# The order of decays and turned pairs in ScalarE's queue of a state-space scan

## The diff under test

ScalarE's queue in the state loop is put in another order. Before it, an iteration held first-half decays of G, first turned pair of G-1, second-half decays of G, second turned pair of G-1. After it, an iteration holds second-half decays of G, first turned pair of G-1, first-half decays of G+1, second turned pair of G-1; the first-half decays of state 1 stand ahead of the loop. No instruction, wait or size is changed.

```diff
--- before.py
+++ after.py
@@ -836,10 +836,13 @@
             for m in range(HALVES):
                 act.wait_ge(s["tail_ok"], m + 1)
                 decays(0, m)
+            decays(1, 0)
             for G in range(1, NS):
-                for m in range(HALVES):
-                    decays(G, m)
-                    turned_outputs(G - 1, m)
+                decays(G, 1)
+                turned_outputs(G - 1, 0)
+                if G + 1 < NS:
+                    decays(G + 1, 0)
+                turned_outputs(G - 1, 1)
             table(act, SILU)
             act.activation(zt.rearrange("p a n -> p (a n)"), zt.rearrange("p a n -> p (a n)"), ACT.Silu)\
                 .then_inc(s["silu_z"], 1)
```

## The program it belongs to

```python
def step(h, inputs):
    d_t, B_t, C_t, u_t = inputs
    dA = jnp.exp(d_t[:, :, None] * A)
    h = h * dA + (d_t * u_t)[:, :, None] * B_t[:, None, :]
    y_t = jnp.einsum('bdn,bn->bd', h, C_t)
    return (h, y_t)
...
_, ys = jax.lax.scan(step, h0, seq)
y = jnp.transpose(ys, (1, 0, 2)) + u * D
y = y * jax.nn.silu(z)
```

## Where the time went without the edit

| what | before |
|---|---|
| median of 3 runs | 574.65 us (574.39 to 576.48) |
| profiled execution, slowest core | 575.65 us, span 573.6 us |
| busy: VectorE, ScalarE, GpSimd, TensorE | 439.6, 341.4, 357.4, 421.6 us |
| decays, ScalarE L816, x128 | 144.0 us busy, mean 1125 ns |
| turned copies, ScalarE L826, x256 | 107.1 us busy, mean 472 ns |
| scans, VectorE L1158, x128 | 181.9 us busy, mean 1421 ns |
| reductions, VectorE L1149, x128 | 77.8 us busy, mean 608 ns; idle before 29.2 us, 28.6 of it until the decays |
| injected inputs, GpSimd L1438, x128 | 248.1 us busy, mean 1959 ns |
| turning, TensorE L532, x512 | 84.1 us busy; idle before 106.5 us, 105.5 of it until a scan |

### One profiled run, no edit

How to read it: one execution, slowest core, us unless ns; L and a number is a source line. 1 busy time by engine, 2 the same in 40 slices (tenths; PEclk the granted TensorE clock), 3 DMA queues, 4 the chain that set the end, 5 groups by cost and what they waited for, 6 DMA issues and landing times. The chain is left out here.

```text
span 573.6 us, 6953 instructions; the slowest of 8 cores (565.6 to 573.6 us)
## 1 busy us (share of the span) xinstructions
PE 421.6 (73%) x1992; PEld 273.0 (48%) x1998; DVE 439.6 (77%) x793; ACT 341.4 (60%) x616; POOL 357.4 (62%) x271
## 2 busy tenths in 40 slices
PE   5989066666666667766666666668996999997986
PEld 3734043333333334333333333335765977656974
DVE  1663988999999998899999999974678746587843
ACT  2116337777777776877777777771366842435841
POOL 2331399988888998888888888833442322342310
PEclk9889569999999998999999999999898899997998
DMA  8701933333333333333332333000520000030000
GB/s 216 180 1 28 294 106 115 112 109 110 111 111 111 110 110 112 110 110 111 110 110 111 111 111 109 1 2 0 203 59 16 1 0 2 2 73 1 1 1 21
DMA packets 15963, 47.45 MB, mean 83 GB/s; under 512 B 2147, under 2 KB 4886, under 8 KB 15542
## 3 DMA queue, kind: packets, MB, share of 16 engines
q1 hardware_dynamic: 15670, 46.56, 25.2%
q0 software_dynamic: 256, 0.46, 0.5%
HBM read 44.80 MB, written 0.57 MB: 79 GB/s over the span
## 5 line engine op out<-in xcount | busy, mean ns | idle before, releaser
L1438 POOL TENSOR_TENSOR arena<-arena 128x836 f32<-128x836 f32 x128 | 248.1, 1959 | 8.7 <-DVE arena L1116 8.7
L1158 DVE TENSOR_TENSOR_SCAN arena<-ps,arena 128x580 f32<-128x580 f32 x128 | 181.9, 1421 | 2.4
L532 PE MATMUL ps<-ident,arena 128*128 128x128 f32 x512 | 84.1, 288 | 106.5 <-DVE arena L1158 105.5
L826 ACT ACTIVATE arena<-ps,arena 128x256 f32<-128x256 f32 x256 | 107.1, 472 | 78.5 <-PE ps L532 78.5
L816 ACT ACTIVATE ps<-arena 128x1024 f32<-128x1024 f32 x128 | 144.0, 1125 | 14.2 <-DVE arena L1110 8.1
L532 PEld LDWEIGHTS ps<-ident,arena 128*128 128x128 f32 x512 | 55.3, 144 | 166.0 <-DVE arena L1158 158.6
L539 PE MATMUL ps<-arena,ident 128*128 128x512 f32 x256 | 133.2, 602 | 0.1
L1149 DVE SCALAR_TENSOR_TENSOR arena<-ps,arena 128x444 f32<-128x444 f32 x128 | 77.8, 608 | 29.2 <-ACT ps L816 28.6
L1447 POOL TENSOR_TENSOR arena<-arena 128x136 f32<-128x136 f32 x64 | 30.7, 480 | 37.7 <-DVE arena L1158 37.7
L1490 POOL TENSOR_TENSOR arena<-arena 128x512 f32<-128x512 f32 x18 | 19.3, 1073 | 44.8 <-DVE arena L1291 41.9
L539 PEld LDWEIGHTS ps<-arena,ident 128*128 128x128 f32 x256 | 39.5, 195 | 0.9 <-ACT arena L826 0.9
(11 more groups left out here) (201 smaller groups left out, 607.6 us busy)
## 6 DMA issues: line engine op xcount, KB each, us to landing
arena<-b_rows SPq DMA_DIRECT2D x64, 512.0 KB, 3.7
arena<-c_rows SPq DMA_DIRECT2D x1, 2176.0 KB, 13.4
arena<-arena SPq DMA_DIRECT2D x4, 512.0 KB, 5.6
first_weights<-in_k_tables SPq DMA_DIRECT2D x1, 1280.0 KB
arena<-in_k_tables SPq DMA_DIRECT2D x1, 1280.0 KB
first_weights<-in_ffn_wqkv SPq DMA_DIRECT2D x1, 768.0 KB
arena<-in_ffn_wqkv SPq DMA_DIRECT2D x1, 768.0 KB
xT<-in_x SPq DMA_DIRECT2D x1, 512.0 KB, 4.7
```

The source lines that it names most:

```text
L532: mm = pe.transpose(bank[:, b * DI + m * P:b * DI + (m + 1) * P], hst[G % STATES][:, m, tokens], ident[:])
L826: o = act.activation(turned_C[n % TURNS][:, b * DI:(b + 1) * DI], bank[:, b * DI:(b + 1) * DI], ACT.Copy, scale=C_cols[:, 2 * k + b, G:G + 1])
L1158: dve.tensor_tensor_scan(hst[G % STATES][:, m, :], decay(m)[:, WARM:], dBu[G % 3][:, m, WARM:], start[:, G % 2, m:m + 1], ALU.mult, ALU.ad ...
L1438: pool.tensor_tensor(dBu[G % 3][:, m, EARLY:], du[:, m, EARLY:], B_row[G % ROWS_B][:, EARLY:], ALU.mult)\
```

## A guess before measuring

VectorE was taken to bound the state loop, its round falling from 4.82 to 4.31 us. Saving 63 x 0.51 = 32 us, less up to 0.7 us given back at the loop's end, gave 542.8 us, range 539.5 to 548.

## Measured

Run time went down by 6.0%.

| what | before | after |
|---|---|---|
| median | 575.57 us (574.39 to 576.97, 4 runs) | 540.49 us (539.74 to 541.23, 4 runs) |
| profiled execution, slowest core | 575.65 us, span 573.6 us | 541.23 us, span 539.1 us |
| first-half scan to second-half reduction, mid-loop | 1.84 us | 1.33 us |
| round of the state loop, mid-loop | 4.82 us | 4.29 us |

The ratio of after to before is 0.9395, 95% interval 0.9366 to 0.9424: 6% faster, 35 us. The forecast was 542.8 us, in a range of 539.5 to 548 us.

A forecast was written before the change was run, and what follows sets the result against it.

The forecast's parts named there:

- VectorE sets the round, and the late decays cost it 0.51 us a state: State loop: VectorE's work fills the 4.82 us round but for the second-half reduction's wait; its chain is 0.51 us too long.
- The second half's decays start early, and the first half's decays still come in time in the slot behind their scan: ScalarE's queue: second-half decays start some 1.5 us earlier; next first-half decays still have about 2 us before they are wanted.
- The round becomes 4.31 us: State loop: with the hole closed and nothing added, VectorE's round becomes 4.82 - 0.51 = 4.31 us.
- ScalarE's work, at most 4.14 us a state, fits under the new round: State loop: two decays of 1.125 us and four copies of 0.472 us, 4.14 us at most, stay under the new round.
- GpSimd at 4.28 us just keeps up and holds a lead: State loop: GpSimd comes next, needing 4.28 us a state back to back, with a lead of injected inputs.
- The milder rival: State loop: GpSimd, with ScalarE and VectorE nearly full, sets a round of 4.4 us, about 548 us; no separate chance given.
- 63 x 0.51 = 32 us: Whole state loop: 0.51 us saved in each of 63 states, 32 us in sum.
- The loop's end gives back up to 0.7 us, and the stages behind are unchanged: Loop's end: state 62's last turned pair and the table load move closer to the last scan, costing up to 0.7 us.
- The strongest way to the other side: State loop: late second turned pair delays TensorE's next turn, then decays; round 4.9 us, about 580 us; slower had chance 0.03.

## Looking back

### Why the prediction was right

The main cause: before the change, ScalarE copied the first turned pair ahead of the second half's decays, and VectorE, the engine that sets the round of the state loop, stood still for those decays in every state. With the new order it never does, and the round falls from 4.82 to 4.29 us; the state loop becomes 35.7 us shorter, and the kernel 35 us (575.57 to 540.49 us).

- *VectorE sets the round, and the late decays cost it 0.51 us a state.* Right. Its reductions waited 28.6 us for decays before and not at all after; from the first-half scan to the second-half reduction 1.84 us became 1.33 us, the number that state 0 had shown before the change.
- *The second half's decays start early, and the first half's decays still come in time in the slot behind their scan.* Right, and both are needed. With only the second half's decays put first and the other decays left behind both turned pairs, the kernel took 556.7 us, since ScalarE stands still 0.81 us for the second turned pair while VectorE's next decays lie behind it. With only the first half's decays put between the turned pairs it took 574.9 us, the time of before (ratio 0.9997, 0.9976 to 1.0019). So the gain is not the sum of the two alone: the first move is worth 19 us by itself, the second nothing by itself and the other 16 us on top of the first.
- *The round becomes 4.31 us.* It became 4.29 us. The missing 0.02 us are about the difference between a reduction that had to wait, 0.62 us, and one that had not, 0.59 us.
- *ScalarE's work, at most 4.14 us a state, fits under the new round.* Right: ScalarE still waits 33.1 us for scans ahead of its decays.
- *GpSimd at 4.28 us just keeps up and holds a lead.* Right, and it was close. With 200 of GpSimd's 836 columns left out, the time did not move (540.5 us); with VectorE's first injected columns left out, which frees 0.35 us a state, it moved only to 539.0 us: the round was about 3.96 us in the first states, while GpSimd's lead lasted, and then VectorE waited for GpSimd in a round of 4.27 us. The milder rival, a round of 4.4 us set by GpSimd and a time of about 548 us, did not come. The Trainium skill, SBUF — State Buffer, section on the two separate sides, says that VectorE and GpSimd share a pair of ports by an exclusive lock, and that VectorE asks for it in a two-port mode or, against a GpSimd instruction that reads SBUF, with two SBUF inputs. The trace agrees that it is not asked for here: in the 240 us from 100 to 340 us after the change VectorE is busy for 238.0 and GpSimd for 240.0 us, GpSimd's pace of 4.28 us is the one that it had in the first states before the change, and each VectorE instruction of the loop that reads two tensors has one of them in PSUM.
- *63 x 0.51 = 32 us.* This is the term that was sized too small: the loop gave 35.7 us. By the timelines, the steady difference, 0.53 us a state, makes 33.2 us of it. Another 0.9 us come from states 1 and 2, whose rounds before the change ended 5.26 and 5.29 us after each other instead of 4.82, and 0.95 us from three rounds between 216 and 232 us of the trace before that took 5.17, 4.90 and 5.34 us; after the change all of these rounds take 4.29 us. The last 0.7 us lie in the two final states, where VectorE has no first columns to inject: before, it waited 0.75 us for the decays there and the round stayed at 4.82 us, and now the round is 3.96 us. The prediction took every state for a mid-loop one.
- *The loop's end gives back up to 0.7 us, and the stages behind are unchanged.* It gave back 0.65 us up to the first write of the mixer's result (7.89 us after the last scan before, 8.54 us after it now, and within 0.03 us the same on all eight cores). Before, the last decays stood between the two turned pairs of state 62; now the second pair comes right behind the first and waits 0.81 us for TensorE, and the table load and the two Silu instructions behind it end later against the last scan. The profiled core took another 0.7 us longer for the later stages. That is no shown difference: from the last scan to the end, the eight cores took 188.1 to 189.7 us before and 187.6 to 190.4 us after.
- *The strongest way to the other side, a feedback through the turned pairs to a round of 4.9 us.* It did not come. TensorE's second turn waits 0.25 us for ScalarE's copy, but the pair that it makes has its place only behind the next decays, where it is ready: ScalarE's waits for turned pairs went from 78.5 to 1.2 us.

### What to carry to other kernels

In a queue that serves two consumers, put first what the engine that sets the round waits for, and place each of the rest where its own input has just become ready, so that the queue never stands at a wait in front of work that is wanted. Cost each order by the whole loop, and count how many states that loop spans: work that comes 0.5 us late is paid in full when it delays the event that releases it again, and by half when the loop closes over two states. And before a second step of this kind, look at the engine that is next: here it stands 0.02 us a state away, so more room on VectorE alone brings 1.5 us.

### What the runs showed of the hardware

- GpSimd's recorded durations grew although its pace did not. In the changed kernel its injected inputs have a mean of 2038 ns and the upright products 551 ns (1959 and 480 ns before), yet where it runs back to back it needed 4.28 us a state, start to start, in both; with VectorE's load cut it ran back to back too, at 4.27 us, with means of 1958 and 470 ns. The records overlap: the upright product at 241.26 us is recorded with 0.58 us, to 241.84, and the next instruction starts at 241.69. By the means the records of a state grew by 2 x 0.079 + 0.071 = 0.23 us, and summing them would have shown a slower engine that is not there. What makes the records longer stays open.
- One round is long whatever the clock. Before the change the round that ends with state 30 took 5.17 to 5.18 us on all eight cores, and 5.16 to 5.18 us on all eight with only the first half's decays moved; with VectorE's load cut, the same round was 0.29 us longer than the others on every core. On the profiled core the granted clock was 1.00 until that state's reduction, which waited 0.77 us for the decays, was done. After the change no core has such a round. What delays the decays in this one state stays open; the new order gives VectorE the room to miss it.
- Before the change a low TensorE clock could reach VectorE. Behind that long round, in which TensorE stood still for 2.00 us ahead of its turn and not for 1.65, the granted clock fell: it was 0.50 of 2.4 GHz, which is 1.2 GHz, from 226 to 229 us. The second turn then took 1.06 us instead of 0.63, ScalarE copied its pair only at 229.10 us, and the decays stood behind it; the two rounds took 4.90 and 5.34 us. That the lower clock made them long is argued, not tested. States 1 and 2 can be compared: from 80 to 84 us the granted clock was 0.50 both before and after the change, and the rounds there took 5.26 and 5.29 us before and 4.29 us after, where the second half's decays no longer stand behind a turned pair.
